# Two of four layer-1 chunks as three reduced-precision passes, with lookups spread evenly, a third buffer of rows and the first fold on GpSimd

## The diff under test

In layer 1 the first two full chunks are split: ScalarE copies the product to fp32r (`z_hi`), VectorE subtracts to get the rest (`z_lo`), and TensorE makes three fp32r passes instead of one fp32 matmul. The two weights are split once, at the start. `M_SLOT` moves. The first fold of a group's `run` (stage 0 of `join`) goes from VectorE to GpSimd, except for the last group. `emb` gets a third buffer, so that a tile's lookups stand one per block in all its groups; those of tile 1 begin in the period before the first group.

```diff
@@ -43,18 +43,32 @@
...
 SCALED_BUFS = AHEAD + 1
-LOOKUP_STEPS = (PER_TILE - 3) * STEPS
+EMB_BUFS = 3
+LAST_LOOKUP = (PER_TILE - 3) * STEPS - 1
+LOOKUPS = {}
+for tile in range(1, TILES):
+    for field in range(FIELDS):
+        at = (tile - 1) * PER_TILE * STEPS + LAST_LOOKUP - (FIELDS - 1 - field)
+        if tile == 1:
+            at = -STEPS + (LAST_LOOKUP + STEPS) * field // (FIELDS - 1)
+        LOOKUPS.setdefault(at, []).append((tile, field))
...
-M_SLOT = [14, 21, 28, 2, 4]
+PASSES = 2
+M_SLOT = [18, 0, 1, 2, 4]
+HI_SLOT, LO_SLOT = [7, 22], [10, 24]
 FAR_HI_SLOT, FAR_LO_SLOT = 24, 27
...
 JOIN_SLOT = [5, 21, 29]
+HALVING_BLOCK = 1
 Z2_SLOT, Z1_SLOT, Z2_T_SLOT = [3, 22], 6, 14
@@ -89,11 +103,15 @@
...
         ids_sb = sb("ids_sb", [P, TILES, FIELDS], mybir.dt.int32)
-        emb = sb("emb", [P, 2, FIELDS, DIM])
+        emb = sb("emb", [P, EMB_BUFS, FIELDS, DIM])
         xe = sb("xe", [P, DIM, FIELDS])
...
         z = sb("z", [P, 2, FULL, COLS])
+        z_hi = sb("z_hi", [P, COLS], F32R)
+        z_lo = sb("z_lo", [P, COLS], F32R)
+        w0_hi = sb("w0_hi", [P, PASSES, N1], F32R)
+        w0_lo = sb("w0_lo", [P, PASSES, N1], F32R)
         z_far = sb("z_far", [P, 2, COLS])
@@ -137,7 +155,7 @@
...
-        h1 = [emb[:, :, :, :].rearrange("p t f d -> p (t f d)").rearrange("p (o b) -> p o b", b=HALF),
+        h1 = [emb[:, 0:2, :, :].rearrange("p t f d -> p (t f d)").rearrange("p (o b) -> p o b", b=HALF),
               z[:, 0, :, :]]
@@ -155,7 +173,7 @@
...
         ident_ready = sem("ident_ready")
-        gathered = sem("gathered")
+        gathered = [sem("gathered_even"), sem("gathered_odd")]
         w0_zeroed = sem("w0_zeroed")
@@ -167,6 +185,10 @@
...
         z_ready = sem("z_ready")
+        z_hi_ready = sem("z_hi_ready")
+        z_lo_ready = sem("z_lo_ready")
+        w0_hi_ready = sem("w0_hi_ready")
+        w0_lo_ready = sem("w0_lo_ready")
         z_far_ready = sem("z_far_ready")
@@ -219,7 +241,7 @@
...
             d, tile = step % DIM, step // DIM
-            return emb[:, tile % 2, slot * HPB + j, d:d + 1]
+            return emb[:, tile % EMB_BUFS, slot * HPB + j, d:d + 1]
@@ -281,9 +303,9 @@
...
                 pool.indirect_dma_start(
-                    out=emb[:, tile % 2, field, :], out_offset=None, in_=tables[field],
+                    out=emb[:, tile % EMB_BUFS, field, :], out_offset=None, in_=tables[field],
                     in_offset=bass.IndirectOffsetOnAxis(ap=ids_sb[:, tile, field:field + 1].bitcast(U32), axis=0),
-                ).then_inc(gathered, 16)
+                ).then_inc(gathered[tile % 2], 16)
@@ -295,6 +317,12 @@
...
+            def halve_runs(g):
+                runs = run[:, g % 2, :, :, :]
+                pool.wait_ge(added, (g + 1) * STEPS * ACC_OPS)
+                pool.tensor_tensor(runs[:, :, 0:2, :], runs[:, :, 0:2, :], runs[:, :, 2:4, :], ALU.add)\
+                    .then_inc(runs_halved, 1)
@@ -320,8 +348,6 @@
...
             for g in range(-1, GROUPS):
-                tile, gt = max(g, 0) // PER_TILE, g % PER_TILE
-                more = g >= 0 and tile + 1 < TILES
                 for c in range(STEPS):
@@ -330,29 +356,28 @@
...
                             far_product(g + 2)
-                    if more and gt == 0 and c == 0:
-                        if tile == 0:
+                    if g >= 1 and c == HALVING_BLOCK:
+                        halve_runs(g - 1)
+                    for tile, field in LOOKUPS.get(g * STEPS + c, []):
+                        if tile == 1 and field == 0:
                             pool.wait_ge(dense_t, 2)
-                        else:
-                            pool.wait_ge(ga_scaled, g * STEPS * A_BANKS)
-                            pool.wait_ge(added, g * STEPS * ACC_OPS)
-                    if more:
-                        start = FIELDS * (gt * STEPS + c) // LOOKUP_STEPS
-                        end = FIELDS * (gt * STEPS + c + 1) // LOOKUP_STEPS
-                        for field in range(start, min(end, FIELDS)):
-                            gather(tile + 1, field)
+                        if tile >= EMB_BUFS and field == 0:
+                            groups = (tile - EMB_BUFS + 1) * PER_TILE
+                            pool.wait_ge(ga_scaled, groups * STEPS * A_BANKS)
+                            pool.wait_ge(added, groups * STEPS * ACC_OPS)
+                        gather(tile, field)
                     if 0 <= step < ALL_STEPS:
...
             def copy_xe(tile):
-                act.wait_ge(gathered, (tile + 1) * FIELDS * 16)
+                act.wait_ge(gathered[tile % 2], (tile // 2 + 1) * FIELDS * 16)
                 if tile:
...
                 for steps in (slice(0, STEPS), slice(STEPS, DIM)):
-                    act.activation(xe[:, steps, :], emb[:, tile % 2, :, steps].rearrange("p f d -> p d f"), ACT.Copy)\
+                    act.activation(xe[:, steps, :], emb[:, tile % EMB_BUFS, :, steps].rearrange("p f d -> p d f"), ACT.Copy)\
                         .then_inc(xe_ready, 1)
@@ -361,6 +386,12 @@
...
+            def high(g, i):
+                act.wait_ge(z_ready, g * FULL + i + 1)
+                if g or i:
+                    act.wait_ge(chunk_done, g * CHUNKS + i if i else (g - 1) * CHUNKS + PASSES)
+                act.activation(z_hi[:, :], chunk(g % 2, SPLIT[i]), ACT.Copy).then_inc(z_hi_ready, 1)
@@ -404,6 +435,9 @@
...
                         relu_high(g + 1)
+                    for i in range(PASSES):
+                        if s == HI_SLOT[i] and g + 2 < GROUPS:
+                            high(g + 2, i)
                     if s == FAR_HI_SLOT and g + 2 < GROUPS:
@@ -421,6 +455,7 @@
...
             act.wait_ge(w0_summed, 1)
+            act.activation(w0_hi[:, :, :], w0_sum[:, 0:PASSES, :], ACT.Copy).then_inc(w0_hi_ready, 1)
             act.activation(w0_far_3[0:FAR_ROWS, :], w0_sum[0:FAR_ROWS, FULL, :], ACT.Copy).then_inc(w0_far_hi_ready, 1)
@@ -437,6 +472,8 @@
...
             copy_xt(1)
+            for i in range(PASSES):
+                high(0, i)
             far_high(0)
@@ -463,6 +500,11 @@
...
         def _(dve):
+            def low(g, i):
+                dve.wait_ge(z_hi_ready, g * PASSES + i + 1)
+                dve.tensor_tensor(z_lo[:, :], chunk(g % 2, SPLIT[i]), z_hi[:, :].bitcast(F32), ALU.subtract)\
+                    .then_inc(z_lo_ready, 1)
@@ -511,7 +553,9 @@
...
                     dve.wait_ge(added, (g + 1) * STEPS * ACC_OPS)
+                    dve.wait_ge(runs_halved, g)
                     dve.tensor_tensor(runs[:, :, 0:2, :], runs[:, :, 0:2, :], runs[:, :, 2:4, :], ALU.add)\
@@ -548,6 +592,9 @@
...
                     block, slot = g * STEPS + s // BANKS, s % BANKS
+                    for i in range(PASSES):
+                        if s == LO_SLOT[i] and g + 2 < GROUPS:
+                            low(g + 2, i)
                     if s == FAR_LO_SLOT and g + 2 < GROUPS:
@@ -555,7 +602,7 @@
...
                             add_sum1(g + 1)
-                    for stage in range(3):
+                    for stage in range(1, 3):
                         if s == JOIN_SLOT[stage] and g >= 1:
@@ -581,6 +628,9 @@
...
             dve.tensor_tensor(w0_sum[:, :, :], w0_sb[:, 0, :, :], w0_sb[:, 1, :, :], ALU.add).then_inc(w0_summed, 1)
+            dve.wait_ge(w0_hi_ready, 1)
+            dve.tensor_tensor(w0_lo[:, :, :], w0_sum[:, 0:PASSES, :], w0_hi[:, :, :].bitcast(F32), ALU.subtract)\
+                .then_inc(w0_lo_ready, 1)
             dve.wait_ge(w0_far_hi_ready, 1)
@@ -605,6 +655,8 @@
...
+            for i in range(PASSES):
+                low(0, i)
             far_low(0)
@@ -643,9 +695,14 @@
...
                     i = SPLIT.index(k)
-                    pe.wait_ge(z_ready, g * FULL + i + 1)
-                    last = pe.matmul(c_ps[:, :], w0_sum[:, ORDER[k], :], chunk(g % 2, k),
-                                     start=(k == 0), stop=(k == CHUNKS - 1))
+                    if i < PASSES:
+                        pe.wait_ge(z_lo_ready, g * PASSES + i + 1)
+                        for n, (w, x) in enumerate(((w0_hi, z_hi), (w0_hi, z_lo), (w0_lo, z_hi))):
+                            last = pe.matmul(c_ps[:, :], w[:, i, :], x[:, :], start=(k == 0 and n == 0), stop=False)
+                    else:
+                        pe.wait_ge(z_ready, g * FULL + i + 1)
+                        last = pe.matmul(c_ps[:, :], w0_sum[:, ORDER[k], :], chunk(g % 2, k),
+                                         start=False, stop=(k == CHUNKS - 1))
                 last.then_inc(chunk_done, 1)
@@ -700,6 +757,7 @@
...
             pe.wait_ge(w0_summed, 1)
+            pe.wait_ge(w0_lo_ready, 1)
             pe.wait_ge(w0_far_ready, 1)
```

## The computation

```python
e = stack([tbl_f[ids[:, f]] for f in range(32)], axis=1)      # (1024, 32, 32): batch, field, dim
def layer(x0, prev, W):                                        # W: (32 * m, 128)
    z = einsum('bhd,bmd->bhmd', x0, prev).reshape(b, h * m, d)
    return relu(einsum('bpd,pn->bnd', z, W))
c1 = layer(e, e, filter_0)         # filter_0: (1024, 128)
c2 = layer(e, c1, filter_1)        # filter_1: (4096, 128)
h = concatenate([sum(c1, -1), sum(c2, -1), dense_ctx], axis=1) # (1024, 272)
h = relu(h @ W_top1 + b_top1); h = relu(h @ W_top2 + b_top2)
y = h @ W_top3                                                 # (1024, 1), all fp32
```

## Baseline

| | before |
|---|---|
| measured time, median of 3 | 1799.84 us (1796.1 to 1800.99) |
| profiled execution: its time, and its span | 1800.95 us, 1799.2 us |
| mean granted TensorE clock | 0.994 of full speed |
| TensorE matmul busy | 1707.1 us (95%) |
| VectorE busy | 1531.7 us (85%) |
| ScalarE busy | 1483.2 us (82%) |
| GpSimd busy | 1381.7 us (77%) |
| GpSimd busy in 26 us, from 982 to 1008 us (lookups running) | 24.02 us |
| GpSimd busy in 26 us, from 904 to 930 us (mostly none) | 17.70 us |
| GpSimd: one product or one sum, 128x512 | 1315 to 1380 ns |
| GpSimd: one lookup | 1068 ns |
| ScalarE: copy of a tile's rows into `xe`, once in 8 groups (from 859.59 us) | 1.74 us on the chain |

### Its profile

The page is one execution under the profiler, slowest core; times in us unless marked ns, Lnnn a source line. Parts: engine busy times, 40 slices in busy tenths (PEclk is TensorE's granted clock), DMA queues, the critical chain, the costliest instruction groups (busy, mean ns, idle before and its releaser), DMA issues.

```text
span 1799.2 us, 27090 instructions
## 1 busy us (share of the span) xinstructions
PE 1707.1 (95%) x6912; PEld 1289.3 (72%) x6912; DVE 1531.7 (85%) x4004; ACT 1483.2 (82%) x5363; POOL 1381.7 (77%) x1094
## 2 busy tenths in 40 slices
PE   0499999999999999999999999999999999999987
PEld 0177777777777777777777777777777777777765
DVE  2078899898999989899988999889998989989895
ACT  1188888888888888888988898888988888888873
POOL 7289976999678876899779996899768997666630
PEclk9999999999999999999999999999999999999988
DMA  4222112222211221122112211222221121111100
GB/s 100 75 75 75 59 63 72 66 66 65 73 62 60 74 66 62 65 75 67 60 66 75 66 58 68 75 64 64 68 72 61 63 75 61 57 67 73 38 1 1
DMA packets 79503, 114.82 MB, mean 64 GB/s; under 512 B 8833, under 2 KB 30913, under 8 KB 79346
## 3 DMA queue, kind: packets, MB, share of 16 engines
q1 hardware_dynamic: 71154, 108.87, 17.0%
q0 software_dynamic: 8192, 4.21, 2.3%
HBM read 104.67 MB, written 8.39 MB: 63 GB/s over the span
## 4 chain that ended last, share of the span: by engine, by line
PE 75%; ACT 7%; DVE 6%; issue 4%; POOL 4%; DMA 2%; SPq 1%; DVEq 0%; POOLq 0%; ACTq 0%
PE g_ps L662 21%; PE g_ps L663 21%; PE g_ps L664 21%; PE c_ps L647 10%; DVE run L501 3%; ACT scaled L381 3%; ACT g_ps L390 3%; DVE run L509 2%; POOL emb L283 2%; DMA x_rows<-xt 1%; POOL z L304 1%; ACT xe L355 1%; DMA z<-x_rows 1%; POOL scaled L297 1%; PE c_ps L643 1%
## 5 line engine op out<-in xcount | busy, mean ns | idle before, releaser
L381 ACT ACTIVATE scaled<-g_ps,emb 128x128 f32<-128x128 f32 x3072 | 890.8, 421 | 46.5 <-PE g_ps L664 44.4
L662 PE MATMUL g_ps<-w_hi,p_hi 128*128 128x512 f32 x2048 | 913.9, 446 | 10.6 <-DVE run L501 5.2
L664 PE MATMUL g_ps<-w_hi,p_lo 128*128 128x512 f32 x2048 | 803.7, 392 | 0.0
L663 PE MATMUL g_ps<-w_lo,p_hi 128*128 128x512 f32 x2048 | 803.4, 392 | 0.0
L390 ACT ACTIVATE g_ps<-g_ps,emb 128x128 f32<-128x128 f32 x2048 | 594.0, 391 | 154.4 <-PE g_ps L664 154.1
L501 DVE SCALAR_TENSOR_TENSOR run<-g_ps,emb,run 128x128 f32<-128x128 f32 x2048 | 576.1, 344 | 53.5 <-PE g_ps L664 15.2
L662 PEld LDWEIGHTS g_ps<-w_hi,p_hi 128*128 128x128 f32 x2048 | 385.7, 188 | 171.6 <-issue 59.1
L297 POOL TENSOR_TENSOR scaled<-scaled 128x512 f32<-128x512 f32 x256 | 346.0, 1351 | 187.3 <-ACT scaled L381 166.9
L663 PEld LDWEIGHTS g_ps<-w_lo,p_hi 128*128 128x128 f32 x2048 | 386.0, 188 | 130.1 <-issue 60.3
L509 DVE TENSOR_TENSOR run<-g_ps,run 128x512 f32<-128x512 f32 x512 | 352.5, 689 | 114.8 <-ACT g_ps L390 93.7
L664 PEld LDWEIGHTS g_ps<-w_hi,p_lo 128*128 128x128 f32 x2048 | 385.3, 188 | 84.2
(11 more groups left out here) (83 smaller groups left out, 415.1 us busy)
## 6 DMA issues: line engine op xcount, KB each, us to landing
z<-x_rows SPq DMA_DIRECT2D x256, 256.0 KB
x_here<-x_rows SPq DMA_DIRECT2D x64, 256.0 KB
z_far<-x_rows SPq DMA_DIRECT2D x64, 192.0 KB
x_rows<-xt SPq DMA_DIRECT2D x128, 64.0 KB
emb<-tbl,ids_sb POOLq DMA_INDIRECT x256
z<-W_top SPq DMA_DIRECT2D x2, 512.0 KB, 5.4
z<-w_a SPq DMA_DIRECT2D x1, 256.0 KB, 2.5
z<-w_b SPq DMA_DIRECT2D x1, 192.0 KB, 2.6
```

The source lines that it names most:

```text
L381: last = act.activation(scaled[:, step % SCALED_BUFS, (at * HPB + j) * N2:(at * HPB + j + 1) * N2], ring(step, slot)[:, j * N2:(j + 1) * N ...
L662: pe.matmul(to, hi, w_hi, start=True, stop=False)
L663: pe.matmul(to, hi, w_lo, start=False, stop=False)
L664: pe.matmul(to, lo, w_hi, start=False, stop=True).then_inc(ready, 1)
```

## A guess before measuring

TensorE was taken to bound an ordinary group still. From 1799.8 us, minus 22 for the passes, plus 7 for groups with the xe copy, 3 for the start and 2 for starved consumers, gave 1790 us, range 1775 to 1812 us.

## Timing with the edit

The edit cost 5.0% of the run time.

The changed kernel takes 1889.54 us (median of 4 runs, 1888.43 to 1891.09) against 1799.43 us (4 runs) before: a ratio of 1.0505, 95% interval 1.0488 to 1.0521. It is 90 us slower.

The account below looks back on a forecast made before the run.

Parts of the forecast that it names:

- What TensorE gives back: On TensorE, three 0.23 us passes replace a 0.86 us fp32 chunk: 0.34 us saved per group, 22 us in all.
- What VectorE takes on: On VectorE, two subtractions of 0.88 us or somewhat more, minus the fold: about 23.7 us busy in a 25.4 us group.
- The fold on GpSimd: Moving the first fold to GpSimd was to free VectorE of 1.39 us per group.
- GpSimd's load: GpSimd gains a 2.7 us fold, loses 2.4 of 6.4 lookups in a busy group, and stays at 24 us.
- The clustered slots: Layer 1's chunks in slots 0, 1, 2 and 4 starve consumers, which catch up later, and could help fill the ring.
- My way to the slower side: Six-bank ring fills every group: 0.5 us TensorE waiting each, 32 us, about 1820 us; slower by over 0.3%: chance 0.25.
- the groups with the copy into `xe`: Groups copying rows into xe, already losing 0.5 us, lose about 1 us more with less ScalarE slack: 7 us in all.
- the start: At the kernel's start, copy, subtraction and passes follow one another twice on a single buffer: about 3 us lost.
- the starved consumers: Consumers starve while layer 1's chunks stand close together and must catch up later: 2 us allowed.

## Looking back

### Why the prediction was wrong

The prediction was 1790 us, with 1775 to 1812 us as its range. The kernel took 1889.5 us.

**What TensorE gives back: right for the passes.** I had three passes at 0.69 us against 0.86 us for an fp32 chunk, 22 us in all. The chain of the changed kernel shows 0.70 us, which makes 20 us. With the two subtractions left out, and all else of the change kept, the kernel took 1779.2 us, 22 us less than the kernel before. That this is the very number of the sum is partly luck: it is a net figure, with the rest of the change in it.

**What VectorE takes on: this step failed.** I priced a subtraction at 0.88 us "or somewhat more" and VectorE's net addition at 0.37 us a group, and concluded that TensorE still bounds. Measured, a subtraction takes 1410 ns in the mean, one of the two takes over 2.2 us in 41 of the 64 groups, the sum of layer 2 went from 724 to 1394 ns, and VectorE's busy time rose by 145 us, which is 2.3 us a group. VectorE is busy 24.82 of 26 us, a group takes 27.48 in place of 25.76 us, and TensorE waits for it.

**The main cause of the 90 us** is that VectorE's instructions with both inputs in SBUF are held while GpSimd runs on SBUF, and the split adds two of them per group. Two runs show it from both sides. With the subtractions' first input read from PSUM (from `c_ps`, so that the result is another) and all waits and slots kept, each took 679 to 692 ns and the kernel 1781.8 us, 108 us less than the changed kernel: more than the whole loss. With all operands kept and GpSimd's products and sums cut to 64 columns of 512, and its fold alike, the subtraction took 710 ns and the kernel 1762.6 us. In the trace of the changed kernel 120 of the 128 subtractions take over 757 ns, and each of these ends 0.55 to 0.56 us after a tensor instruction of GpSimd. The Trainium skill, "SBUF — State Buffer", section "Who interferes with whom", states this rule: a VectorE instruction with two SBUF inputs contends with a GpSimd instruction that reads SBUF, since its second input comes through the read interface that the two share, and the later one blocks; one with at most one SBUF input, outside the modes that use two ports, does not. The 683 ns against 1410 ns agree with it. That the later one blocks does not show in the recorded starts: 39 of the longest subtractions begin 0.54 to 0.56 us before GpSimd's sum, and yet end after it.

The lookups' new places have a part in this that the prediction did not price either. Those 39 all begin while a lookup is running, with the sum right behind it, and take 2.4 us; after the last lookup no subtraction takes over 1.6 us, and a group takes 26.9 us. An instruction that met a lookup alone was not held (694 ns at most, with the fold back on VectorE). No run moved the lookups by themselves, so that their share of the 90 us stays open.

The signs stood in the profile of the kernel before. The same kind of subtraction, on the same 512 columns, took 884 ns in the mean where the one with a PSUM input, `p_lo`, took 678 ns; and a fold of 512 columns took 1117 ns. I took 884 ns for the instruction's own price. It was a mean of held and free ones, from 683 to 1704 ns with 772 ns as the median:

```profile
L470 DVE TENSOR_TENSOR z_far<-z_far x64: 683/772/1704, 73.5 to 1702.7; 32x512 fp32r<-32x512 f32 x64
```

How many are held, and for how long, depends on what stands beside them on GpSimd.

**The fold on GpSimd: counted as relief, was a cost.** I gave VectorE back 1.39 us a group. With the fold put back on VectorE and the rest of the change kept, the kernel took 1868.3 us, 21 us less; with fp32 chunks the same move gave 16.7 us (1829.1 to 1812.4 us). With fp32 chunks and the fold on GpSimd, the three other SBUF instructions of VectorE grew by 111 us, more than the 88.7 us it had been freed of. What the fold costs on GpSimd when the subtractions are not held was not run. The Trainium skill, "Perfetto Trace Analysis", section "Optimizing Scalar/DVE Operations", warns that moving work between these two engines might not help as they share a read port; here it cost time both times that it was tried.

**GpSimd's load: partly right.** I estimated the fold at 2.7 us and GpSimd no fuller than in its busiest groups; it took 2.4 us with the subtractions' input in PSUM and 2.8 us in the changed kernel. What I missed is that its work is a load on VectorE as well.

**The clustered slots: not the cause.** My way to the slower side was that ScalarE and VectorE, at about 94% with layer 1's chunks close together, let the ring of six PSUM banks fill in every group, at 0.5 us of TensorE waiting. TensorE did wait, 1.64 us of 26, but with the chunks where they are and the subtractions reading PSUM it had no idle time in a stretch of 26 us and the kernel took 1781.8 us. The new slots and even lookups cost 10.8 us by themselves (1812.4 us with nothing else of the change), again with VectorE's SBUF instructions longer (884 to 1497 ns for the subtraction of the far chunk). Which of the two moves did that no run shows; after that kernel's last lookup its groups followed each other after 25.7 us, as before the change, so that the slots alone cost nothing there. I had also taken back 12 us, for the groups with the copy into `xe`, the start and the starved consumers. In the trace of the kernel whose subtractions read PSUM, the groups with the copy take 27.0 to 27.5 us among groups of 25.3 us, at least 1.7 us over, where I had 0.5 us and 1 us more; and the second group's `p_lo` starts 2.2 us later than before (99.2 against 97.0 us), where I had 3 us for the start. The 2 us for the starved consumers can't be read apart.

### What to carry to other kernels

Before an elementwise instruction is added to VectorE, or moved from it to GpSimd, look at where its inputs lie. If both are in SBUF, and GpSimd is busy with tensors most of the time, its price is its free duration plus a good part of a GpSimd instruction (1410 ns in place of 683 ns here, beside instructions of 1300 ns), and its siblings can grow with it. How much depends on how the two engines' instructions fall beside each other, so that a single part of a change has no fixed price: fp32 chunks in place of three passes were 20 us dearer by TensorE's steps, and 50 us in the kernel. An input that can come from PSUM takes the instruction out of that contention; the shortest and the longest time of a group of instructions tell at once whether it is held, where a mean hides it.

### What was not expected of the hardware

- Twice as slow by one operand: the same subtraction of 128x512 elements takes 683 ns with one input in PSUM and 1410 ns with both in SBUF, beside the same instructions of GpSimd.
- Holds go both ways: the far product on GpSimd, 1286 ns in the median before, takes 1738 ns in the changed kernel, and GpSimd's fold 2855 ns, where it takes 2402 ns when VectorE's subtractions read PSUM. (The far product stays at 1742 ns there; it meets other VectorE instructions.)
- The wait looks like one for GpSimd's whole instruction, with the work behind it: a held subtraction of 512 columns ends 0.54 to 0.56 us after GpSimd's, and a held fold of 1024 columns, in the kernel before, 1.08 to 1.09 us after it. Free, they take 0.68 and 1.21 us.
- A lookup alone holds nothing for long (694 ns at most), but a subtraction that begins during one, with a GpSimd sum right behind it, takes 2.4 us.
- In a periodic kernel holds lock in: a subtraction of about 2.4 us returns at the same place in most groups until the last lookup, so that the mean is not that of chance meetings. Taking the fold off GpSimd moved the long hold to another instruction (1238 to 1804 ns).
